# A gated attention and quantised FFN kernel: two engines normalise the first batches, and the first weight's load, maxima and quantisation are moved

### What is the reference?

```python
# layernorm(x), then attention twice (global, local parameters), keys and values from ctx
scores = einsum('bhdn,bhen->bhde', q*wq + bq, k*wk + bk) * 512**-0.5
att    = einsum('bhde,bhen->bhdn', softmax(scores), v*wv + bv)
x = x + tanh(g_xattn) * (2.0 * (att_global + att_local) * wp + bp)
# FFN: D = 512, H = 2048
def quant(t): scale = max(max(|t|), 1e-6) / 127; return round(t / scale), scale
def qlinear(t, w, b): tq, st = quant(t); wq, sw = quant(w); return (tq @ wq.T + b) * (sw * st)
x = x + tanh(g_ffn) * qlinear(gelu(qlinear(layernorm(x), w1, b1)), w2, b2)
```

### What does the change do?

- ScalarE normalises only tiles 0 and 1 of batches 0 and 1; VectorE normalises tiles 2 and 3.
- The third load of `w1` is issued ahead of the loop, before the keys, `x` and transposed context that the loop loads first; the fourth follows in the loop's first turn.
- The 16 maxima of `w1` are taken at other places: 2 in round -1, 3 in round 0, one in each of the rounds 1 to 5, and 6 at the start of round 6. The statistics of batch 2 move from round -1 to round 0.
- The eighth piece of `w1` is quantised by VectorE in round 7, and no longer by GpSimd as its last one.
- TensorE runs 4 filling matmuls between the constants and the first Gram product, and no longer 11 with waits between them.

```diff
@@ -168,7 +168,7 @@
         bn_done, aggr_done, ln_step, nmr_done = (sem(n) for n in ("bn_done", "aggr_done", "ln_step", "nmr_done"))
         q_done, ks_step, g_done, sk_done, rh_done = (sem(n) for n in
             ("q_done", "ks_step", "g_done", "sk_done", "rh_done"))
-        kc_done, ya_done = sem("kc_done"), sem("ya_done")
+        kc_done, ya_done, w1v_done = sem("kc_done"), sem("ya_done"), sem("w1v_done")
         a_done, aT_done, L_done, r_done = (sem(n) for n in ("a_done", "aT_done", "L_done", "r_done"))
         gw_done, s_done, exp_done = (sem(n) for n in ("gw_done", "s_done", "exp_done"))
         rz_done, rw_done, en_done, t_done, tn_done, tl_done = (sem(n) for n in
@@ -239,7 +239,10 @@
 
             def load_w2(q):
 
-                sp.wait_ge(w1q_done, q + 1)
+                if q < PIECES - 1:
+                    sp.wait_ge(w1q_done, q + 1)
+                else:
+                    sp.wait_ge(w1v_done, 1)
                 sp.dma_start(w_stage[:, bass.ds(q * PW, PW)].rearrange("p (k n) -> p k n", n=D),
                              w2_v[q]).then_inc(w2_in[2 * q // PIECES], 16)
 
@@ -256,14 +259,15 @@
             load_k(2)
             load_x(3)
             load_cT(1)
+            load_w1(2)
             for b in range(2, B):
                 if b + 1 < B:
                     load_k(b + 1)
                 if b + 2 < B:
                     load_x(b + 2)
                 load_cT(b)
-                if b in (2, 3):
-                    load_w1(b)
+                if b == 2:
+                    load_w1(3)
             for q in range(PIECES):
                 load_w2(q)
 
@@ -387,7 +391,7 @@
                     for q in range(2, 5):
                         quantise_w1(q)
                 if b == B - 1:
-                    for q in range(5, PIECES):
+                    for q in range(5, PIECES - 1):
                         quantise_w1(q)
                 if b == B:
                     rstd_out(b - 1)
@@ -467,7 +471,7 @@
 
                 act.wait_ge(nmr_done, b + 1)
                 wait(act, g_done, b - 1)
-                for i in range(NT):
+                for i in range(NT if b > 1 else 2):
                     nc.scalar.activation(q_sb[b % 2][:, i].rearrange("p h d -> p (h d)"), X[:, b, i, :], ACT.Identity,
                                          scale=rstd1[:, i:i + 1], bias=nmr1[:, i:i + 1]).then_inc(q_done, 1)
 
@@ -568,6 +572,13 @@
             V = nc.vector
 
             dve.sem_inc(out_done, 2 * NT)
+            def normalise(b):
+
+                dve.wait_ge(nmr_done, b + 1)
+                for i in (2, 3):
+                    V.tensor_scalar(q_sb[b % 2][:, i].rearrange("p h d -> p (h d)"), X[:, b, i, :], rstd1[:, i:i + 1],
+                                    nmr1[:, i:i + 1], ALU.mult, ALU.add).then_inc(q_done, 1)
+
             def statistics(b):
 
                 for i in range(NT):
@@ -651,6 +662,13 @@
                 V.tensor_reduce(w2max4[:, k:k + 1], w_stage[:, k * CW:(k + 1) * CW], AX.X, ALU.max,
                                 apply_absolute_value=True).then_inc(w2_step, 1)
 
+            def quantise_last_w1():
+
+                w = w_stage[:, (PIECES - 1) * PW:PIECES * PW]
+                V.tensor_scalar(w, w, ISW1, MAGIC, ALU.mult, ALU.add).then_inc(w1_step, 1)
+                dve.wait_ge(w1_step, 4 * NH + 5)
+                V.tensor_scalar(w1q[:, (PIECES - 1) * PW:PIECES * PW], w, -MAGIC, 1.0, ALU.add, ALU.mult).then_inc(w1v_done, 1)
+
             def reciprocals(b):
 
                 dve.wait_ge(exp_done, 8 * b + 8)
@@ -699,19 +717,19 @@
 
             statistics(0)
             weight_constants()
+            normalise(0)
             statistics(1)
-            w1_max(range(0, 3))
             dve.wait_ge(blocks_in, 32)
             for b in range(-1, B):
                 if 1 <= b and b + 2 < B:
                     statistics(b + 2)
                 if b == B - 2:
-                    w1_max(range(13, 16))
+                    w1_max(range(10, 16))
                 if b + 1 < B:
                     columns(b + 1)
                     products(b + 1)
                 if 1 <= b < B - 2:
-                    w1_max([b + 7])
+                    w1_max([b + 4])
                 if b == B - 2:
                     dve.wait_ge(w1_step, 4 * NH)
                     V.tensor_reduce(W1MAX, w1max, AX.X, ALU.max).then_inc(w1_step, 1)
@@ -719,10 +737,9 @@
                     largest_square(b - 1)
                 if b == -1:
                     key_rows(0)
-                    w1_max([3])
+                    normalise(1)
                 if b == 0:
                     key_rows(1)
-                    w1_max(range(4, 6))
                 if b == B - 2:
                     w1_scale()
                 if b == B - 1:
@@ -730,17 +747,20 @@
                     value_weights(b)
                     constant_row(b)
                     largest_of_tiles(b - 1, range(NT - 1, NT))
+                    quantise_last_w1()
                 elif b >= 0:
+                    if b == 0:
+                        statistics(2)
                     constant_row(b)
                     value_weights(b)
                 if b + 1 < B:
                     scores(b + 1)
                 if b == -1:
-                    statistics(2)
+                    w1_max(range(0, 2))
                     reciprocals(0)
                     weighted(0)
                 if b == 0:
-                    w1_max(range(6, 8))
+                    w1_max(range(2, 4))
                 if b >= 0:
                     add_product(b, range(NT - 1))
                     if b + 1 < B:
@@ -748,6 +768,8 @@
                     if b + 2 == B:
                         weighted(b + 1)
                     add_product(b, range(NT - 1, NT))
+                    if b == 0:
+                        w1_max([4])
             largest_of_tiles(B - 1, range(NT))
             V.tensor_scalar(ve2[:, T - 4:T], ssq[:, T - 4:T], 1.0 / D, EPS, ALU.mult, ALU.add).then_inc(last_ve, 1)
 
@@ -1022,12 +1044,8 @@
             for n, bank in enumerate((2, 3, 7)):
                 mm = nc.tensor.matmul(PS[:, bank, :], ones[0:1, :], row_vectors[:, n * D:(n + 1) * D], start=True, stop=True)
             mm.then_inc(spread_done, 1)
-            keep_warm(2, 6)
             pe.wait_ge(nmr_done, 1)
-            keep_warm(3, 6)
-            for i in range(NT - 1):
-                pe.wait_ge(q_done, i + 1)
-                keep_warm(2, 6)
+            keep_warm(4, 6)
             pe.wait_ge(consts, 9)
             for b in range(-1, B):
                 if b + 1 < B:
@@ -1090,7 +1108,8 @@
             pe.wait_ge(xs_step, 6)
             keep_warm(3)
             transposes(0, 0)
-            pe.wait_ge(w1q_done, PIECES)
+            pe.wait_ge(w1q_done, PIECES - 1)
+            pe.wait_ge(w1v_done, 1)
 
             def group(g, s, turn, last):
                 for h in range(KH):
```

### Where does the old version spend its time?

The page is one execution under the profiler, slowest core; times in us unless marked ns, Lnnn a source line. Parts: engine busy times, 40 slices in busy tenths (PEclk is TensorE's granted clock), DMA queues, the critical chain, the costliest instruction groups (busy, mean ns, idle before and its releaser), DMA issues.

```text
span 387.4 us, 5934 instructions
## 1 busy us (share of the span) xinstructions
PE 367.0 (95%) x2105; PEld 217.1 (56%) x2128; DVE 312.6 (81%) x592; ACT 263.0 (68%) x482; POOL 112.3 (29%) x174
## 2 busy tenths in 40 slices
PE   6989959999999897999999999999999999999995
PEld 4766838877886793454535545545444444444442
DVE  3479679999998868999999998978598686687653
ACT  1578756899886754889859896887999996600000
POOL 2645646878786690069000000000000000000000
PEclk9999969999999999999999999999999999999999
DMA  7999957977311561667739740000599999921123
GB/s 224 334 393 357 386 173 239 305 219 217 111 39 72 171 211 56 271 272 322 294 144 379 299 191 2 1 0 29 220 374 415 426 419 425 323 113 54 54 110 109
DMA packets 14529, 84.75 MB, mean 219 GB/s; under 512 B 1889, under 2 KB 2145, under 8 KB 5026
## 3 DMA queue, kind: packets, MB, share of 16 engines
q1 hardware_dynamic: 13840, 83.89, 57.6%
q10 hardware_dynamic: 658, 0.46, 0.5%
HBM read 54.99 MB, written 29.36 MB: 218 GB/s over the span
## 4 chain that ended last, share of the span: by engine, by line
PE 72%; DVE 16%; POOL 4%; issue 3%; DMA 2%; ACT 1%; DVEq 0%; POOLq 0%; SPq 0%; ACTq 0%
PE PS L1141 28%; PE PS L1110 16%; PE PS L1014 7%; DVE hmax L838 6%; PE PS L956 6%; PE PS L997 3%; DMA ring<-in_w1T 2%; DVE hmax L651 2%; PE PS L942 2%; PE PS L976 2%; PE PS L1008 2%; POOL ring L369 2%; DVE ring L797 2%; POOL w1q L371 2%; PE PS L964 2%
## 5 line engine op out<-in xcount | busy, mean ns | idle before, releaser
L536 ACT ACTIVATE ring<-PS,bias,sc 128x512 f32<-128x512 f32 x128 | 97.0, 782 | 23.8 <-PE PS L1110 9.8
L1110 PE MATMUL PS<-mid,w1q 128*128 128x512 bf16 x500 | 111.0, 379 | 2.1 <-DVE mid L825 1.1
L1141 PE MATMUL PS<-w2q,w1q 128*128 128x512 bf16 x501 | 110.0, 379 | 1.1 <-DVE w1q L908 0.6
L1141 PEld LDWEIGHTS PS<-w2q,w1q 128*128 128x128 bf16 x512 | 49.9, 98 | 60.9 <-issue 0.5
L1110 PEld LDWEIGHTS PS<-mid,w1q 128*128 128x128 bf16 x512 | 49.4, 98 | 60.7 <-ACT ring L536 1.4
L838 DVE TENSOR_REDUCE hmax<-ring 128x1 f32<-128x2048 f32 x30 | 67.5, 2278 | 5.4 <-ACT ring L536 5.4
L555 ACT ACTIVATE ring<-ring,sc 128x2048 f32<-128x2048 f32 x30 | 57.4, 1990 | 6.2 <-DMA ring<-spilled_hidden 6.2
L899 DVE TENSOR_SCALAR w1q<-ring 128x2048 bf16<-128x2048 f32 x30 | 36.6, 1224 | 22.8 <-PE PS L1141 19.3
L1014 PEld LDWEIGHTS PS<-w2q,ring 128*128 128x128 f32 x256 | 30.3, 198 | 6.9 <-issue 6.9
L1014 PE MATMUL PS<-w2q,ring 128*128 128x128 f32 x256 | 31.7, 284 | 0.0
L956 PE MATMUL PS<-ring 128*128 128x129 f32 x256 | 29.9, 275 | 0.0
(11 more groups left out here) (111 smaller groups left out, 408.2 us busy)
## 6 DMA issues: line engine op xcount, KB each, us to landing
spilled_hidden<-ring SPq DMA_DIRECT2D x20, 1024.0 KB, 3.9
ring<-spilled_hidden SPq DMA_DIRECT2D x20, 1024.0 KB, 8.2
ring<-in_ctx SPq DMA_DIRECT2D x8, 1024.0 KB, 9.7
ring<-in_ctxT SPq DMA_DIRECT2D x8, 1024.0 KB, 5.3
X<-in_x SPq DMA_DIRECT2D x7, 1024.0 KB, 12.6
out<-X SPq DMA_DIRECT2D x7, 1024.0 KB, 9.7
ring<-in_w1T SPq DMA_DIRECT2D x4, 1024.0 KB, 9.4
ring<-in_w2T SPq DMA_DIRECT2D x8, 512.0 KB, 3.4
```

The lines of the kernel that those rows point to most:

```text
L536: nc.scalar.activation(ring[:, s * CH + c, (h % CH) * N:(h % CH + 1) * N], PS[:, hidden_bank(s, h), :], ACT.Gelu, scale=S1, bias=bias1[:, ...
L1110: mm = nc.tensor.matmul(PS[:, hidden_bank(s, h), :], w1v[:, k, h * P:(h + 1) * P], xqT[:, s, k, :], start=(k == 0), stop=(k == NH - 1))
L1141: mm = nc.tensor.matmul(PS[:, par * NT + i, :], hq[:, c, k, i * P:(i + 1) * P], w2v[:, kk, :], start=(kk == 0), stop=(kk == KH - 1))
```

### How long did it take before?

| | |
|---|---|
| median of 3 runs | 389.68 us (388.99 to 390.98) |
| profiled execution, its own time | 389.17 us |
| span of its profile | 387.4 us |
| TensorE matmul busy | 367.0 us (95%) |
| VectorE busy | 312.6 us (81%) |
| ScalarE busy | 263.0 us (68%) |
| GpSimd busy | 112.3 us (29%) |
| chain that ended last, by engine | TensorE 72%, VectorE 16%, GpSimd 4%, issue 3%, DMA 2% |
| granted TensorE clock over the span | 0.99 of full speed |

### What did the forecast say?

The prediction took TensorE to set the pace from round 2 on, with round 1 lengthened by VectorE's wait on w1. It summed 6.5 + 0.2 - 0.3 - 0.3 + 1.0 = 7.1 us gained, giving 382.6 us, range 380.3 to 385.3 us.

### Faster or slower?

Faster: a run takes 1.6% less time than it did.

The kernel after takes 383.12 us (median of 4 runs, 382.96 to 385.26); the kernel before, measured again beside it, takes 390.07 us. The medians lie 6.95 us apart. The ratio over the runs is 0.9838 with a 95% interval of 0.9815 to 0.9862: 1.6% faster. The span of the profiled execution falls from 387.4 to 381.2 us, by 6.2 us.

The account below looks back on a forecast made before the run.

Parts of the forecast that it names:

- the wait of VectorE on the third load of w1 in round 1: Round 1: VectorE stands 3.96 us before the ninth maximum of w1 until the load lands at 49.28 us; TensorE then waits.
- 6.5 us gained there: Round 1: it should fall from 19.98 us to nearly 13.4 us once the ninth maximum of w1 comes in round 4.
- 0.2 us gained for the whole fill: Ahead of round 1: the earlier first Gram product, mostly given back through the late statistics of batch 2, leaves 0.2 us gained.
- 0.3 us lost for one maximum more at the end of round 0: Before round 1: VectorE's extra maximum of w1 costs 0.3 us.
- this chain up to ScalarE: Round 0: late statistics of batch 2 let ScalarE normalise it only at about 34.1 us, not 33.44; batch 1's exponentials follow.
- the first Gram product 2.7 us earlier: In the fill: the first Gram product starts about 2.7 us earlier, but most of that is given back.
- Six maxima at the start of round 6: Round 6: six maxima instead of three delay VectorE, which has about 1 us of slack; 0.3 us lost.
- The last piece of w1 on VectorE: At the end: without the eighth piece on GpSimd, 1.0 us is gained.
- the release of GpSimd: At the end: GpSimd's last power, starting at 144.43 us, has input at about 142.3; the next step needs XALL at 144.33.

### Why was the prediction right, and where single steps missed?

**The main cause is the wait of VectorE on the third load of w1 in round 1, and it was named.** The kernel before had a maximum of w1 in round 1 whose data landed at 49.28 us; VectorE stood for 3.96 us, and TensorE for 3.94 us behind it. Changing the order of the loads alone took the kernel from 389.93 to 382.3 us; moving the maxima (and the statistics of batch 2) alone took it to 383.91 us. Either part removes the wait, and either alone brings some 6 us or more, of which 1.5 to 1.6 us came ahead of round 1, with a faster start of TensorE that is told below. They do not add up, since there is one wait to remove. Splitting the first normalisations between ScalarE and VectorE, with fewer filling matmuls, brought 1.2 us alone. So the whole change (383.12 us) is no faster than the moved loads alone: with these alone the fourth Gram product, which opens round 2, starts at 52.06 us, with the whole change at 53.98 us.

**The wait cost more than its length.** The kernel before, from its timeline and its windows:

```profile
52.81 2.09 PE L1008 MATMUL PS<-ring 32*128 32x512 f32 x8 [3.94 <-DVE ring L673]
...
54.83 4.99 PE L1014 MATMUL PS<-w2q,ring 128*128 128x128 f32 x32
```

```profile
52.00:59.00 7.00, 6.19 (x35) 4.69 (x36) 4.88 (x27) 3.19 (x16) 0.73 (x1) 0.62 0.19 81
```

Round 1 was 6.5 us longer than a later round, of which 3.9 us are the wait. A further 2.1 us are TensorE at a lower clock behind it: the kernel before shows a granted clock of 0.62 of full speed between 52 and 59 us, that is 1.2 GHz for part of the stretch, and its matmuls on the constant row and the values take 2.09 and 4.92 us in the chain that ended last (4.99 us in the timeline), after the change 1.14 and 3.80 us. The prediction counted this by taking the difference of whole rounds (19.98 and 13.42 us) and not the length of the wait. The Trainium skill, "TensorE: Matmul & The Clock Gate", Part 1, says that the reduced clock is the default and activity lifts it; the traces agree, as the low clock follows TensorE's idle 3.94 us, and is absent where it idled 2.0 us, in the kernel with only the first normalisations split.

**Round 1 did not fall to 13.4 us.** Predicted were 6.5 us gained there, measured are 3.7 us (19.98 to 16.26 us). The step that failed is the price of moving the statistics of batch 2 into round 0: I gave 0.2 us gained for the whole fill (the work ahead of round 1) and 0.3 us lost for one maximum more at the end of round 0 (in all, five maxima now come before round 1, and eight came before). With these statistics back in round -1, exchanged with two maxima of w1 and nothing else altered, the kernel took 381.31 instead of 383.12 us, and the fourth Gram product started 2.0 us earlier. Late statistics hold back GpSimd's scale and bias, ScalarE's normalisation of batch 2 (from 34.46 us, after standing for 3.85 us) and, as ScalarE works in order, its exponentials of batch 1, whose weights TensorE transposes in round 1. I had followed this chain up to ScalarE, but booked its cost against the start of round 1 instead of inside round 1.

**Round 1 starts 1.95 us earlier, where nearly nothing was expected.** The two errors cancel for the most part, which is luck: 6.5 + 0.2 - 0.3 = 6.4 us were forecast up to round 2, 5.67 us measured. The earlier start is mostly not the merit of the split normalisation. With that part and the fewer filling matmuls undone, the third Gram product, which opens round 1, starts at 38.22 us against 37.89 us, and the kernel takes 383.33 us against 383.12 us. 1.6 of the 1.95 us are there without it; they come with a faster start of TensorE (2.8 to 2.9 us instead of 5.5 us for the matmuls of the constants), which the two traces of the kernel before lack for a reason that stays open. All six other kernels have it, also those with only the loads or only the maxima moved.

**The split of the first normalisations gave its lead back.** The prediction had the first Gram product 2.7 us earlier and most of that given back. With the split and the fewer filling matmuls it starts 1.6 us earlier than with the other parts of the change alone (12.72 instead of 14.35 us), and 0.3 us of that are left at the third. A part was lost on TensorE itself: the first Gram product took 4.45 us instead of 3.74 us and the second, at a granted clock of 0.78 instead of 1.00, 4.68 us instead of 3.81 us. All three kernels with the split have a slow first Gram product in their traces (4.45, 4.47 and 5.72 us, against 3.74 us in the four without it). The second varies between them: with the statistics of batch 2 put back it ran at full clock in 3.74 us. That the fewer filling matmuls are the cause was not tested apart from the split.

**Six maxima at the start of round 6 cost nothing** (0.3 us was forecast). The lead over the kernel before is 5.67 us when round 2 begins and still 5.67 us at the last round's constant row, a sum on VectorE for which TensorE's last products of the round wait (133.43 and 127.76 us).

**The last piece of w1 on VectorE brought 0.4 us, not 1.0 us.** From the constant row of the last round to the first quantised `x`, the kernel before takes 146.58 - 133.43 = 13.15 us and the kernel after 140.56 - 127.76 = 12.80 us; the three kernels with only the loads, only the maxima or only the normalisation changed, in which GpSimd keeps the piece, take 13.19 us, and the other two in which VectorE has it 12.80 and 12.81 us. The prediction had the release of GpSimd (2.1 us, of which VectorE's own input allows 1.0 us) but no cost on VectorE, where the two instructions took 1.20 + 1.41 = 2.61 us and pushed the additions of the last batch back by 0.75 us: they start 3.76 us after the constant row (131.52 - 127.76) instead of 3.01 us (136.44 - 133.43). The step behind GpSimd's release needs VectorE's largest value over all of `x`, and this was ready 11.56 us after the constant row (139.32 us) instead of 10.90 us (144.33 us): 0.66 of the 1.0 us went there. 0.29 us of it is the later start of its chain; another 0.32 us is its first instruction, on 128x4 elements, which took 0.48 us instead of 0.16 us and ended, at 137.22 us, with GpSimd's seventh piece (137.20 us). The timeline of the kernel after shows what GpSimd did beside VectorE's two instructions on the piece:

```profile
128.49 1.12 POOL L373 TENSOR_SCALAR ring<-ring,sc 128x1024 f32<-128x1024 f32 x1
...
128.96 1.20 DVE L668 TENSOR_SCALAR ring<-ring,sc 128x1024 f32<-128x1024 f32 x1
...
129.70 1.35 POOL L375 TENSOR_SCALAR w1q<-ring 128x1024 bf16<-128x1024 f32 x1
130.19 1.41 DVE L670 TENSOR_SCALAR w1q<-ring 128x1024 bf16<-128x1024 f32 x1
```

Each starts while GpSimd works on the same kind of data and ends about 0.6 us after GpSimd's (130.16 and 129.61 us, 131.60 and 131.05 us). A VectorE instruction of the same kind with twice the elements takes 1.23 us elsewhere in this kernel, so 0.6 us is my estimate for one of 1024 elements, and the rest fits waiting for GpSimd. GpSimd's own instruction, 1.04 us elsewhere, is stretched to 1.35 us. The Trainium skill, "SBUF — State Buffer", section "SBUF: two separate sides", calls the port pair that VectorE and GpSimd share an exclusive lock which the first to come holds for its whole instruction, where VectorE's runs in a two-port mode or has two inputs in SBUF and GpSimd's reads SBUF; these rows agree with a lock, and do not name the mode. A run with GpSimd idle here was not made, so this reason is argued and not shown.

Together: 5.67 us up to round 2, 0 in rounds 2 to 6, 0.35 us behind the last constant row make 6.02 us at the first quantised `x`, of 6.2 us in the span, against 7.1 us forecast. The measured median of 383.12 us lies only 0.5 us above the forecast 382.6 us, because the two profiled executions are 6.13 us apart (389.17 and 383.04 us) and the medians 6.95 us.

### What carries over to other kernels?

When an engine that feeds the critical one stands for a load, look first at which load it needs at that place: either the load goes up in the queue or the consumer goes down in the program, and doing both pays once. Take the gain of removing a wait from the difference between the disturbed round and a steady one, since the clock behind the wait is part of its price, and then walk every instruction that was moved to make room, here the statistics of batch 2, through all engines that wait for it. Try each part alone too: here the moved loads alone took 382.3 us and the whole change 383.12 us. Work given from GpSimd to VectorE while GpSimd is busy is to be priced above its time alone, as the two pieces here took 2.61 us together, where I estimate 1.2 us.

### What did the runs show of the hardware that was not expected?

- VectorE's instructions on data in on-chip memory took longer beside GpSimd's: two normalising instructions of 128x512 took 1.00 us on VectorE beside an idle GpSimd and 2.67 us beside its sums of the keys; the piece of w1 took 1.41 us where about 0.6 us was to be expected from a neighbour of twice the size (1.23 us).
- TensorE's granted clock was 0.62 of full speed from 52 to 59 us behind 3.94 us of idleness, but 1.00 where it had stood for 2.0 us.
- Three float32 matmuls of one row took 5.48 and 5.49 us in two traces of the kernel before, at a granted clock shown as 1.00, and 2.8 to 2.9 us in the traces of six other kernels. The cause is open.
